# Graph network, one core: 1,024 rows of every propagation round fetched by SyncE one by one instead of by 8 of GpSimd's gathers

## What was changed

Blocks 14 and 26 of every round get only 10 of their 14 gathers from POOL (columns 0 to 7 and 12 to 13). The rows of columns 8 to 11 are fetched by SP: for each of the 128 partitions it loads four indices from SBUF into registers and issues four DMAs of one row of 256 bytes each, into a tile `gs` of its own for each of the two blocks. SP starts on them when the round's indices are there and the stores of the round before have landed, and goes through block 14's 512 rows and then block 26's. DVE weights such a block in three pieces. The stores of the finished rows move from SP to ACT, and the stores of Z all come at the end of the last round.

```diff
@@ -1753,6 +1753,9 @@
         def rounds():
 
             PAIR = 2 * NBR
+            BY_SP = (14, 26)
+            FROM_SP = 8
+            ROWS_SP = 4
             with ExitStack() as c:
                 def two(nm, shape, dt=F32):
                     return [sb(f"round_{nm}{u}", shape, dt, c) for u in range(2)]
@@ -1766,6 +1769,7 @@
                 g, sq, rows = [two(nm, [P, TR, D]) for nm in ("g", "sq", "rows")]
                 msg, sc = [two(nm, [P, D * TR]) for nm in ("msg", "sc")]
                 lf = two("lf", [P, D])
+                gs = two("gs", [P, ROWS_SP, D])
                 st = two("st", [P, 5, TR])
                 mwr = sb("round_mw", [P, 2], F32, c)
                 pW = ps("round_pW", [P, 512], F32, c)
@@ -1776,6 +1780,7 @@
                 s_ixa, s_ixb, s_ld, s_st, s_zst = (sem("round_even_index"), sem("round_odd_index"), sem("round_loaded"),
                                                    sem2("round_stored"), sem("z_stored"))
                 s_g = sem2("round_gathered", keep=True)
+                s_row = sem2("round_rows_fetched")
                 s_kr, s_tr, s_am, s_z0 = sem("round_key_spread"), sem("round_key_rows"), sem("round_matrices"), sem("round_z_cleared")
                 s_mul, s_scan, s_car, s_tmp, s_fix = [sem(f"round_{x}") for x in ("weighted", "scanned", "carried", "carry_spread",
                                                                                  "fixed")]
@@ -1788,6 +1793,15 @@
 
                 def by_t(tile):
                     return tile[:, :].rearrange("p (f t) -> p t f", t=TR)
+
+                def pooled(b):
+
+                    return TR - ROWS_SP if b % NBR in BY_SP else TR
+
+                def gathers(b):
+
+                    return sum(pooled(k) for k in range(b % 2, b + 1, 2))
+                EACH = [gathers(PAIR - 2 + u) for u in range(2)]
 
                 with nc.Block(no_gpsimd_drain=True) as block:
                     @block.sync
@@ -1801,20 +1815,30 @@
                             sp.sem_inc(s_st[u], 16)
 
                         def body(pr, last=False):
-                            for b in range(PAIR):
-                                u, half, k = b % 2, b // NBR, b % NBR
-                                if b == NBR:
-                                    sp.wait_ge(s_g[1], 16 * TR * (pr * NBR + NBR // 2))
-                                    sp.wait_ge(s_g[0], 16 * TR * (pr * NBR + NBR // 2))
+                            for half in range(2):
+                                rsem(sp, s_ixa if half == 0 else s_ixb, 16 * (pr + 1) if half == 0 else 16, s_go)
+                                for w in range(2):
+                                    rsem(sp, s_st[w], 16 * (1 + pr * NBR + half * (NBR // 2)), s_go)
+                                for j in range(2):
+                                    fetch_rows(half, j)
+                                if half == 0:
+                                    for w in range(2):
+                                        sp.wait_ge(s_g[w], 16 * (pr * EACH[w] + gathers(NBR - 2 + w)))
                                     sp.dma_start(ix[0].rearrange("p (b t) -> p b t", t=TR), qt).then_inc(s_ixa, 16)
-                                sp.wait_ge(s_rows, pr * PAIR + b + 1)
-                                sp.dma_start(blocks(h_tab[1 - half][0:NP, :], TR)[k], rows[u][:, :, :]).then_inc(s_st[u], 16)
-                                if last and half == 1 and k > 0:
-                                    sp.wait_ge(s_zadd, pr * PAIR + b)
-                                    store_z(k - 1)
                             if last:
-                                sp.wait_ge(s_zadd, (pr + 1) * PAIR)
-                                store_z(NBR - 1)
+                                for k in range(NBR):
+                                    sp.wait_ge(s_zadd, pr * PAIR + NBR + k + 1)
+                                    store_z(k)
+
+                        def fetch_rows(half, j):
+
+                            c0 = BY_SP[j] * TR + FROM_SP
+                            for p in range(P):
+                                _, found = nc.values_load_multi_w_load_instructions(
+                                    ix[half][p:p + 1, c0:c0 + ROWS_SP], engines=[mybir.EngineType.SP], min_val=0, max_val=NP,
+                                    skip_runtime_bounds_check_because="the tables hold positions 0 to NP alone")
+                                for r in range(ROWS_SP):
+                                    sp.dma_start(gs[j][p:p + 1, r, :], h_tab[half][bass.ds(found[r], 1), :]).then_inc(s_row[j], 16)
 
                         def store_z(k):
                             sp.dma_start(blocks(z_rows[0:NP, :], TR)[k].rearrange("p t w -> p (t w)"),
@@ -1837,7 +1861,12 @@
                                     for w in range(2):
                                         rsem(pool, s_st[w], 16 * (1 + pr * NBR + half * (NBR // 2)), s_go)
                                 rsem(pool, s_mul, pr * PAIR + b + 1, s_go)
-                                gather(pool, h_tab[half][:, :], at(ix[half], k), g[u], s_g[u])
+                                if k in BY_SP:
+                                    for t in (0, FROM_SP + ROWS_SP):
+                                        w = FROM_SP if t == 0 else TR
+                                        gather(pool, h_tab[half][:, :], at(ix[half], k)[:, t:w], g[u][:, t:w, :], s_g[u])
+                                else:
+                                    gather(pool, h_tab[half][:, :], at(ix[half], k), g[u], s_g[u])
                         with pool.Fori(0, NL // 2 - 1) as pr:
                             body(pr)
                         body(NL // 2 - 1)
@@ -1887,6 +1916,7 @@
                                 act.wait_ge(s_nrm, n + 1)
                                 a.activation(st[u][:, 3, :], st[u][:, 2, :], ACT.Tanh).then_inc(s_th, 1)
                                 act.wait_ge(s_rows, n + 1)
+                                act.dma_start(blocks(h_tab[1 - half][0:NP, :], TR)[b % NBR], rows[u][:, :, :]).then_inc(s_st[u], 16)
                                 a.activation(fx[u][:, 0:TR, :], rows[u][:, :, :], ACT.Copy,
                                              scale=mwr[:, half:half + 1]).then_inc(s_zw, 1)
                         with act.Fori(0, NL // 2 - 1) as pr:
@@ -1911,6 +1941,10 @@
                         dve.wait_ge(s_z0, 1)
                         o.restart()
 
+                        def weigh(u, k, t, end, rows_in):
+
+                            o.did(v.tensor_tensor(by_t(msg[u])[:, t:end, :], rows_in, cols(at(pW, k)[:, t:end], D), ALU.mult))
+
                         def z_add(pr, b):
 
                             u, k = b % 2, b % NBR
@@ -1924,8 +1958,17 @@
                                 n = pr * PAIR + b
                                 if k == 0:
                                     o.did(v.tensor_copy(mwr[:, half:half + 1], mwB[:, bass.ds(2 * pr + half + 1, 1)]))
-                                dve.wait_ge(s_g[u], 16 * TR * (pr * NBR + b // 2 + 1))
-                                v.tensor_tensor(by_t(msg[u]), g[u][:, :, :], cols(at(pW, k), D), ALU.mult).then_inc(s_mul, 1)
+                                dve.wait_ge(s_g[u], 16 * (pr * EACH[u] + gathers(b)))
+                                w = TR
+                                if k in BY_SP:
+                                    j, w = BY_SP.index(k), FROM_SP
+                                    dve.wait_ge(s_row[j], 16 * P * ROWS_SP)
+                                    dve.sem_inc(s_row[j], -16 * P * ROWS_SP)
+                                    weigh(u, k, w, w + ROWS_SP, gs[j][:, :, :])
+                                    weigh(u, k, w + ROWS_SP, TR, g[u][:, w + ROWS_SP:TR, :])
+                                    o.done()
+                                v.tensor_tensor(by_t(msg[u])[:, 0:w, :], g[u][:, 0:w, :], cols(at(pW, k)[:, 0:w], D),
+                                                ALU.mult).then_inc(s_mul, 1)
                                 dve.wait_ge(s_mul, n + 3)
                                 dve.wait_ge(s_fl, n + 1)
                                 v.tensor_tensor_scan(sc[u][:, :], pF[:, 0:TR * D], msg[u][:, :], 0.0, op0=ALU.mult,
```

## What the kernel has to compute

```python
def spmm(H):
    return jax.ops.segment_sum(edge_vals[:, None] * H[edge_src], edge_dst, num_segments=n)
H = X
Z = manifold_weights[0] * H
for l in range(1, L + 1):          # L = 10
    H = spmm(H)
    Hn = jnp.linalg.norm(H, axis=1, keepdims=True)
    H = H / (Hn + EPS) * jnp.tanh(Hn + EPS)
    Z = Z + manifold_weights[l] * H
```

## The kernel as it stood

| | before |
|---|---|
| time, median of 3 runs | 12442.65 us (12428.51 to 12446.69) |
| the profiled execution: its time, its span | 12430.08 us, 12427.9 us |
| busy PE / DVE / ACT / POOL | 4709.1 / 8044.7 / 2310.3 / 7992.1 us |
| POOL's gathers in the rounds | 3920 (392 per round), 3698.7 us busy |
| first and last weighting of a block in the rounds | 5609.8 and 10748.3 us |
| SP's wait for rows to store in the rounds | 5046.3 us in 280 waits |

### One profiled run, no edit

How to read it: one execution, slowest core, us unless ns; L and a number is a source line. 1 busy time by engine, 2 the same in 40 slices (tenths; PEclk the granted TensorE clock), 3 DMA queues, 4 the chain that set the end, 5 groups by cost and what they waited for, 6 DMA issues and landing times. The chain is left out here.

```text
span 12427.9 us, 99965 instructions
## 1 busy us (share of the span) xinstructions
PE 4709.1 (38%) x20741; PEld 3114.6 (25%) x20741; DVE 8044.7 (65%) x18820; ACT 2310.3 (19%) x4623; POOL 7992.1 (64%) x8239
## 2 busy tenths in 40 slices
PE   7778871888997788770000000000000000000000
PEld 2345440774556555560000000000000000000000
DVE  8887766456773577677676666766667666654245
ACT  1222222222222222231111111111111111100100
POOL 7527770757772577407676676766767667676766
PEclk9998885559997899885555555555555555555555
DMA  2212114432114311361222222222222223332233
GB/s 86 89 28 53 29 24 104 90 83 38 26 26 104 62 25 25 72 153 50 50 51 49 51 50 50 51 49 50 50 50 51 48 51 72 79 96 67 53 88 88
DMA packets 925802, 748.82 MB, mean 60 GB/s; under 512 B 688938, under 2 KB 691882, under 8 KB 925354
## 3 DMA queue, kind: packets, MB, share of 16 engines
q1 hardware_dynamic: 658314, 486.76, 13.9%
q0 software_dynamic: 263424, 259.03, 12.7%
q10 hardware_dynamic: 3744, 0.19, 0.0%
HBM read 404.34 MB, written 341.03 MB: 60 GB/s over the span
## 5 line engine op out<-in xcount | busy, mean ns | idle before, releaser
L310 POOL DMA_INDIRECT round_g<-h_tab,round_ix x3920 | 3698.7, 944 | 1891.5 <-issue 1710.9
L1859 PE MATMUL round_pC<-round_sc,round_A 128*128 128x64 f32 x560 | 184.7, 426 | 4844.6 <-DVE round_sc L1931 4844.6
L1568 PE MATMUL conv_pU<-spl,conv_zT 128*128 128x320 f32 (+2 forms) x4704 | 1537.2, 456 | 51.8 <-DVE conv_cmb L1688 48.4
L1859 PEld LDWEIGHTS round_pC<-round_sc,round_A 128*128 128x128 f32 x560 | 140.3, 311 | 4889.1 <-issue 4889.1
L1928 DVE TENSOR_TENSOR round_msg<-round_g,round_pW 128x896 f32<-128x896 f32 x280 | 471.3, 1683 | 1057.8 <-DMA round_g<-h_tab,round_ix 1057.8
L1568 PEld LDWEIGHTS conv_pU<-spl,conv_zT 128*128 128x128 f32 (+2 forms) x4704 | 825.7, 195 | 461.9 <-issue 242.9
L1525 POOL DMA_INDIRECT mx_n<-conv_rows,conv_nx x784 | 767.0, 978 | 264.1 <-issue 237.3
L421 POOL DMA_INDIRECT r_rows<-m_rr,pos_src x392 | 390.0, 995 | 413.0 <-ACT m_rr L576 292.4
L1518 POOL DMA_INDIRECT conv_g<-y_rows,conv_ix x392 | 392.6, 1001 | 406.1 <-DMA conv_ix<-src_d 265.8
L1873 ACT ACTIVATE round_pF<-round_same 128x896 f32<-128x896 f32 x281 | 259.1, 922 | 1850.6 <-DVE round_sc L1931 1839.0
L1931 DVE TENSOR_TENSOR_SCAN round_sc<-round_pF,round_msg 128x896 f32<-128x896 f32 x280 | 566.6, 2023 | 10.4
(11 more groups left out here) (345 smaller groups left out, 14226.0 us busy)
## 6 DMA issues: line engine op xcount, KB each, us to landing
h_tab<-round_rows SPq DMA_DIRECT2D x280, 448.0 KB, 2.6
round_g<-h_tab,round_ix POOLq DMA_INDIRECT x3920, 2.6
mx_n<-bysrc_empty SPq DMA_DIRECT2D x56, 448.0 KB
sum_s<-sum_rows SPq DMA_DIRECT2D x56, 448.0 KB, 2.6
n_conv_ga<-mx_n SPq DMA_DIRECT2D x56, 448.0 KB, 3.7
sum_g<-r_rows SPq DMA_DIRECT2D x28, 462.0 KB, 3.9
x_rows<-n_net_o SPq DMA_DIRECT2D x28, 455.0 KB, 3.5
xd_rows<-bysrc_gx SPq DMA_DIRECT2D x28, 448.0 KB
```

What stands on the lines that cost most here:

```text
L310: pool.indirect_dma_start(out=dst[:, t, :], out_offset=None, in_=table, in_offset=bass.IndirectOffsetOnAxis(ap=idx[:, t:t + 1], axis=0)).t ...
L1568: x = t_.matmul(pU[par].rearrange("p j o -> p (j o)"), zT[par][0:w, k, :], splw[0:w, k, :], start=(k == 0), stop=(k == 2))
L1859: x = t_.matmul(pC[:, u, 0:D], Am[:, k, :], by_t(sc[u])[:, TR - 1, :], start=True, stop=(k == 0))
```

## Expected

It took POOL's gathers to bound the rounds: 80 fewer at 1.24 us remove 99 us, nearly all kept if SP keeps up at about 0.43 us a row, giving 12,345 us, range 12,325 to 13,150.

## Timing with the edit

Change in run time: +8.8%.

The change made the kernel slower: 13531.33 us (median of 4 runs, 13523.99 to 13541.03) against 12444.18 us for the kernel before on the same chip, a ratio of 1.0877 (95% interval 1.0858 to 1.0896), or 1,087 us.

The account below looks back on a forecast made before the run.

Parts of the forecast that it names:

- The pace before: In the rounds: POOL's gathers, 0.94 us plus a 0.30 gap, fill 486 of 515.7 us; DVE isn't the limit.
- When the rows are due: SP's rows: block 14 due about 243 us into the round, block 26 about 447, allowing 0.475 and 0.44 us a row.
- the break-even: SP's cost per row at which the change neither gains nor loses, put near 0.47 us.
- The price of a row: SP's issue: 0.29 us plus 0.07 for the address; with four indices per load about 0.43 us, just inside.
- The rival: SP's register loads bring a row to 0.55 us, a round to 599 us, the kernel to about 13,270; slower 0.39.
- the turn: Passage between rounds; with the last two blocks put at 36 us in the slower case's round.
- Stores on ScalarE, weighting in three pieces, transfers beside the gathers: Beside the rounds' gathers: the stores on ACT and the two extra weightings were said to fit in slack.
- The gain of a gather: POOL's path: 80 of 3920 gathers dropped at 1.24 us each remove 99 us, nearly all of it kept.

## Review

### Why the prediction was wrong

**The main cause.** SyncE cannot fetch 1,024 rows in the time of a round. Each row costs it 0.58 us of its own instructions: 0.285 us for the transfer, 0.139 us for the address in registers and 0.155 us as a quarter of a register load from SBUF. That makes 594 us a round, where the gathers that were left to GpSimd need some 480. VectorE waited for these rows 20 times, 1,344 us in all, and the kernel went from 12,444 to 13,531 us. With the register loads taken out and as many row transfers as before (of other rows), a row cost 0.43 us, the wait vanished, and the kernel took 12,284 us. With half of the rows, loads included, nobody waited either, and it took 12,352 us.

**The pace before: right.** The prediction said that GpSimd's gathers, 1.24 us each, bound the rounds, and that VectorE has room. Wherever SyncE kept up, fewer gathers made the kernel faster by more than their own time.

**When the rows are due: nearly right.** It put a row's allowance at 0.475 us for block 14 (due 243 us into the round) and 0.44 us for block 26 (447 us), with the break-even near 0.47. With the loads taken out, VectorE came to the two blocks about 264 and 471 us into the round, some 20 us later than put, which allows 0.52 and 0.46 us. The runs leave the break-even between 0.43 us a row, where nobody waited, and 0.53 us (all rows for block 26, eight indices per load, one run), where the kernel lost 599 us; at 0.58 us it lost 1,087.

**The price of a row: the step that failed.** The prediction put it at about 0.43 us: 0.29 for a single-row issue, 0.07 for the address, and the rest, about 0.07, for a quarter of a load. The issue was right (0.285 us). The address took 0.139 us, twice as much, in two register instructions with a pause after each. The trace before held this price: in front of line 1129's issue at 2248.25 us stand both instructions, and the first of them begins 0.139 us earlier. The prediction went by the 0.11 us gap in front of the next issue, where only the second stands. The load took 0.621 us for four indices, 0.155 a row, more than twice as much; no row of the profile before showed a register load, and the prediction filled that gap with what would still fit.

Either miss alone leads past the break-even of 0.47 by the prediction's own sum: 0.29 + 0.07 + 0.155 = 0.515 with the load as measured, 0.29 + 0.139 + 0.07 = 0.50 with the address as measured. Taking the loads out altogether turned the sign. That a row then cost the 0.43 us of the forecast is a coincidence: it was 0.27 us for the transfer, 0.15 for the address and nothing for a load.

The Trainium skill gives a floor for a `tensor_load` on its page "DMA: Bandwidth & Descriptors", section "Latency and other measured facts": about 600 ns, which the compiler spreads by unrolling four times. The trace comes near it for four indices, 561 ns in the median (465 at least) and 0.621 us to the next start; at eight the load had grown to 794 ns, so the floor isn't the whole price. An estimate with the page's figure, 0.6 / 4 = 0.15 us for the load beside the prediction's other two terms, is 0.29 + 0.07 + 0.15 = 0.51 us a row, past its break-even.

**The rival: right in kind, short in size.** As the strongest way to the other side it named register loads that bring a row to 0.55 us, a round of 1024 x 0.55 + 36 us and 13,270 us. The row cost 0.58 and the turn took 33 us: 627 us a round, 13,531 us. The prediction gave slower a chance of 0.39, and its range ended at 13,150, below the rival's own time.

**Stores on ScalarE, weighting in three pieces, transfers beside the gathers: right.** That these would fit into slack is borne out as a whole: in both kernels in which SyncE kept up they were all there, and both were faster than before.

**The gain of a gather: too small.** It was put at 1.24 us; both faster kernels gained 1.8 us for each gather dropped (142 us for 80 with the register loads taken out, 73 us for 40 with half of the rows). The part beyond 1.24 us, 43 and 23 us, is about what GpSimd's regular pauses became less: beyond the usual 0.30 us they came to 86 us in all before, to 40 us with the loads taken out and to 64 us with half of the rows. Why there are pauses stays open (below).

### What to carry to other kernels

Work handed to an idle engine has to meet a date, so price each of its instructions, and when one term has no row in the profile, give it a bound and let the range reach to where that bound leads, not to where the plan would still work. A queue of small transfers with addresses from registers is paid for on the issuing engine: here 0.42 us a row before its index is even loaded. Where such a split is close to break-even, moving less is the safer form: half of the rows gave 73 us, all of them took away 1,087.

### What the runs showed of the hardware

A register load from SBUF on SyncE took 561 ns for four indices and 794 ns for eight, and from start to next start 0.621 and 0.873 us.

GpSimd's gathers pause at regular places. The timeline of POOL in the kernel before (start, duration, in brackets the idle time before):

```profile
5727.46 0.94 POOL L310 DMA_INDIRECT round_g<-h_tab,round_ix  x1 [0.30 <-issue]
5731.11 0.94 POOL L310 DMA_INDIRECT round_g<-h_tab,round_ix  x1 [2.71 <-issue]
5732.36 0.95 POOL L310 DMA_INDIRECT round_g<-h_tab,round_ix  x1 [0.31 <-issue]
```

Such a pause stands in front of a block's second gather, 2.1 to 3.7 us long. In the ten rounds before it comes after every eighth block, that is after 112 gathers, 34 times; the trace names no releaser, and no fetch of instructions falls into the one shown. In all four kernels with shortened blocks it is missing wherever one of the eight blocks before it was short, and only there: with one short block in a round 25 are left, with two 15. Nineteen fewer, each some 2.5 us longer than the usual 0.30, come to about the 45 us of extra gain. What causes them, and why a short block spares one, was not tried.
